# A new order of work on every engine in two stages of a decoder, a dropped clamp, and two maxima moved to TensorE

**Profile.** The page is one execution under the profiler, slowest core; times in us unless marked ns, Lnnn a source line. Parts: engine busy times, 40 slices in busy tenths (PEclk is TensorE's granted clock), DMA queues, the critical chain, the costliest instruction groups (busy, mean ns, idle before and its releaser), DMA issues. The chain is left out here.

```text
span 2940.3 us, 85155 instructions
## 1 busy us (share of the span) xinstructions
PE 2571.4 (87%) x35310; PEld 1821.1 (62%) x35332; DVE 2263.1 (77%) x4052; ACT 1418.3 (48%) x2549; POOL 475.2 (16%) x662
## 2 busy tenths in 40 slices
PE   7788888898887679999999986987599998988998
PEld 6666666676665446777676753443376776665665
DVE  3899998999999417888888774978678777871787
ACT  6667666766774102333232223544365565551454
POOL 2233223322332100000000000005400000000122
PEclk9899999999997689999999998999899999998999
DMA  2001101111101140121221024519931211112342
GB/s 85 25 11 33 54 32 40 32 48 38 40 32 40 37 182 29 51 69 54 72 65 58 30 68 154 181 67 351 295 120 58 86 58 58 61 54 93 117 128 79
DMA packets 172715, 234.23 MB, mean 80 GB/s; under 512 B 17858, under 2 KB 94018, under 8 KB 171332
## 3 DMA queue, kind: packets, MB, share of 16 engines
q1 hardware_dynamic: 172356, 229.01, 23.6%
HBM read 136.18 MB, written 92.80 MB: 78 GB/s over the span
## 5 line engine op out<-in xcount | busy, mean ns | idle before, releaser
L718 ACT ACTIVATE delta_product<-delta_line,delta_conv_w 128x256 f32<-128x256 f32 x576 | 247.3, 498 | 0.2
L1273 PE MATMUL ctxatt_banks<-ctxatt_xT,ctxatt_wq 128*128 128x256 f32 x1024 | 233.0, 381 | 2.9 <-ACT ctxatt_qT L1349 2.1
L1312 PE MATMUL ctxatt_banks<-ctxatt_wo,ctxatt_oT 128*128 128x512 f32 x512 | 228.1, 598 | 4.9 <-DVE ctxatt_norm_y L1424 4.9
L1273 PEld LDWEIGHTS ctxatt_banks<-ctxatt_xT,ctxatt_wq 128*128 128x128 f32 x1024 | 190.1, 191 | 28.6 <-ACT ctxatt_qT L1349 3.3
L944 DVE TENSOR_TENSOR delta_squares<-delta_t_sys 128x30 f32<-128x30 f32 (+14 forms) x480 | 187.5, 391 | 12.9
L947 DVE TENSOR_TENSOR delta_t_sys<-delta_t_sys,delta_squares 128x30 f32<-128x30 f32 (+14 forms) x480 | 159.3, 332 | 16.6
L1312 PEld LDWEIGHTS ctxatt_banks<-ctxatt_wo,ctxatt_oT 128*128 128x128 f32 x512 | 95.3, 191 | 115.2 <-issue 108.7
L455 POOL TENSOR_TENSOR delta_product<-delta_product 128x1024 f32<-128x1024 f32 x48 | 126.6, 2638 | 238.3 <-ACT delta_product L718 238.3
L2226 PE MATMUL wkv_banks<-decay_woT,wkv_oT 128*128 128x512 f32 x256 | 132.8, 679 | 35.4 <-DVE wkv_oT L2426 35.4
L1359 ACT ACTIVATE ctxatt_probsT<-ctxatt_banks 128x512 f32<-128x512 f32 x128 | 69.5, 594 | 188.8 <-PE ctxatt_banks L1294 188.7
L1349 ACT ACTIVATE ctxatt_qT<-ctxatt_banks 128x512 f32<-128x512 f32 x64 | 38.2, 597 | 226.8 <-PE ctxatt_banks L1273 226.8
(11 more groups left out here) (346 smaller groups left out, 6261.4 us busy)
## 6 DMA issues: line engine op xcount, KB each, us to landing
h<-ffn_hid SPq DMA_DIRECT2D x66, 256.0 KB, 2.1
ffn_hid<-h SPq DMA_DIRECT2D x6, 1536.0 KB
delta_xT<-xT SPq DMA_DIRECT2D x16, 512.0 KB, 5.2
delta_x<-x SPq DMA_DIRECT2D x16, 512.0 KB, 3.7
xT<-delta_newT SPq DMA_DIRECT2D x16, 512.0 KB, 2.9
x<-delta_new SPq DMA_DIRECT2D x16, 512.0 KB, 4.0
ctxatt_xT<-xT SPq DMA_DIRECT2D x16, 512.0 KB, 4.7
ctxatt_x<-x SPq DMA_DIRECT2D x16, 512.0 KB, 4.8
```

The source lines that it names most:

```text
L718: made = act.activation(slot(n, i)[:, j - 1, g].rearrange("p (b t) -> p b t", b=B), line[:, i, g, :, j:j + P], ACT.Copy, scale=conv_w[:, i ...
L1273: mm = pe.matmul(b_q[:, i * B * P:(i + 1) * B * P], wq[:, k, pair * P:(pair + 1) * P], xT_sb[:, n.parity, k], start=k == 0, stop=k == KB - 1)
L1312: mm = pe.matmul(b_o[:], oT[:, b, k, :], wo[:, k, :], start=k == 0, stop=k == PAIRS - 1)
```

**Starting point.**

| | us |
|---|---|
| median of 3 runs | 2945.38 (2942.61 to 2945.44) |
| the profiled execution | 2942.35, span 2940.3 |
| TensorE matmul busy | 2571.4 (87%) |
| VectorE busy | 2263.1 (77%) |
| ScalarE busy | 1418.3 (48%) |
| GpSimd busy | 475.2 (16%) |

**Reference program.**

```python
def delta_rule(q, k, v, beta):              # L0 attention, after projections and short convolutions
    # q and k are normalised by their length over each head of 32 columns
    def step(S, inp):
        q_t, k_t, v_t, b_t = inp
        pred = einsum('bhk,bhkv->bhv', k_t, S)
        S = S + b_t[..., None, None] * (k_t[..., None] * (v_t - pred)[..., None, :])
        return S, einsum('bhk,bhkv->bhv', q_t, S)

def act_fake_quant(x, clip_factor):         # L0 feed-forward: one scale for the whole tensor
    scale = sigmoid(clip_factor) * max(abs(x)) / 127
    return clip(round(x / scale), -128, 127) * scale

def wkv_step(carry, kv):                    # L1 attention: decaying average
    aa, bb, pp = carry
    k_t, v_t = kv
    p = maximum(pp, u + k_t)
    wkv_t = (exp(pp - p) * aa + exp(u + k_t - p) * v_t) / (exp(pp - p) * bb + exp(u + k_t - p) + 1e-9)
    p2 = maximum(w + pp, k_t)
    e1b, e2b = exp(w + pp - p2), exp(k_t - p2)
    return (e1b * aa + e2b * v_t, e1b * bb + e2b, p2), wkv_t
```

**Patch.** The delta rule and the decaying average get a new order of pieces on TensorE, ScalarE, VectorE and GpSimd, and on the decaying average's DMA queue; all of these lists are written out for all steps instead of looped. In the delta rule the clamp of the sums of squares at 1e-30 goes; ScalarE's square root adds 1e-30 as its bias instead. In the decaying average two tiles get a copy per half (`fresh`, `quot`) and one semaphore becomes two, so that the two halves no longer wait for each other. In the feed-forward network both GpSimd maxima over partitions become a transpose by TensorE, a reduction of the row and a copy by VectorE, and a transpose back. The weights of the decaying average are loaded one matrix per step in steps 2 to 5 of the network's second half, its vectors after the last of those steps.

```diff
 # delta rule
-        INVERT_OPS, SS_OPS = 5, 3
+        INVERT_OPS, SS_OPS = 5, 2
...
-                pipelined(sp, STEPS, 4, step, 2)
+                unrolled(sp, STEPS, 4, step)
...
-                    act.activation(root[:], ss[:], ACT.Sqrt).then_inc(rooted, 1)
+                    act.activation(root[:], ss[:], ACT.Sqrt, bias=tiny[:]).then_inc(rooted, 1)
...
                     c.did(dve.tensor_reduce(ss[:, i], squares[:, i], AX, ALU.add))
-                    if i == 1:
-                        c.settle()
-                        c.did(dve.tensor_scalar(ss[:], ss[:], 1e-30, None, ALU.max))
...
-                    c.link(dve.tensor_reduce(o_ss[:], o_squares[:], AX, ALU.add))
+                    c.did(dve.tensor_reduce(o_ss[:], o_squares[:], AX, ALU.add))
+
+                def rms_add(n):
+                    c = Chain(dve, rms, n, RMS_OPS)
+                    c.count = 1
+                    c.settle()
                     c.link(dve.scalar_tensor_tensor(o_ss[:], q_norm[:, n.parity], DD * RMS_EPS / 4, o_ss[:], ALU.mult, ALU.add))
...
                 def step(n):
-                    t1, t2, t3 = n.back(1), n.back(2), n.back(3)
+                    t1, t2, t3, t4 = n.back(1), n.back(2), n.back(3), n.back(4)
+                    if t2:
+                        mask(t2, 0)
+                        mask(t2, 1)
+                    if t1:
+                        turn_beta(t1)
...
-                pipelined(dve, STEPS, 3, step, 2)
+                unrolled(dve, STEPS, 4, step)
 # feed-forward network, first half (the second half's maximum likewise)
-                    pool.wait_ge(topped, 1)
-                    pool.partition_all_reduce(top_all[:], top[:], P, bass.bass_isa.ReduceOp.max).then_inc(topped, 1)
...
                         dve.tensor_reduce(top[:], tops[:], AX, ALU.max).then_inc(topped, 1)
-                        dve.wait_ge(topped, 2)
+                        dve.wait_ge(top_turned, 1)
+                        c.link(dve.tensor_reduce(top_row[:, P:P + 1], banks[0:1, 7, 0:P], AX, ALU.max))
+                        dve.tensor_copy(top_row[:, 0:P], top_row[:, P:P + 1].to_broadcast([1, P])).then_inc(topped, 1)
+                        dve.wait_ge(top_turned, 2)
                         dve.wait_ge(clip_done, 1)
-                        c.link(dve.scalar_tensor_tensor(x_scale[:], top_all[:], 1.0 / QMAX, clip[:, 0:1], ALU.mult, ALU.mult))
+                        c.link(dve.scalar_tensor_tensor(x_scale[:], banks[:, 7, P:P + 1], 1.0 / QMAX, clip[:, 0:1], ALU.mult, ALU.mult))
+                        dve.sem_inc(topped, 1)
...
                         for g, (k, b) in enumerate(BLOCKS):
+                            if g == 1:
+                                pe.wait_ge(topped, 1)
+                                pe.transpose(banks[0:1, 7, 0:P], top[:], ident[:]).then_inc(top_turned, 1)
+                            if g == 4:
+                                pe.wait_ge(topped, 2)
+                                pe.transpose(banks[:, 7, P:P + 1], top_row[:, 0:P], ident[0:1, 0:1]).then_inc(top_turned, 1)
+                            if g == 7:
+                                pe.wait_ge(topped, 3)
...
 # loads of the decaying average's weights
-                        if isinstance(n.index, int) and n.index == 1:
-                            decay.load(sp, decay_here)
+                        if isinstance(n.index, int) and 2 <= n.index < 6:
+                            decay.load_matrix(sp, n.index - 2, decay_here)
+                        if isinstance(n.index, int) and n.index == FSTEPS:
+                            decay.load_vectors(sp, decay_here)
...
 # decaying average
-        fresh = sb("fresh", [P, UQ, B, WT])
+        fresh = sb("fresh", [P, QUADS, UQ, B, WT])
...
-        quot = sb("quot", [P, UQ, B, WT])
+        quot = sb("quot", [P, QUADS, UQ, B, WT])
...
+        averaged = [sem(f"averaged{q}") for q in range(QUADS)]
...
                 def step(n):
-                    t1, t2, t3 = n.back(1), n.back(2), n.back(3)
-                    if t1:
-                        for i in range(3):
-                            project(t1, 0, i)
-                    if t3:
-                        turn_new(t3, 0, t1)
-                    if t1:
-                        project(t1, 1, 0)
-                    if t2:
-                        output(t2, 0)
-                        output(t2, 1)
-                    if t3:
-                        turn_new(t3, 1, t1)
-                    if t1:
-                        project(t1, 1, 1)
-                        project(t1, 1, 2)
-
-                unrolled(pe, WSTEPS, LAG, step)
+                    t1, t2, t3, t4, t5 = n.back(1), n.back(2), n.back(3), n.back(4), n.back(5)
+                    if t2:
+                        project(t2, 0, 0)
+                    if t5:
+                        turn_new(t5, 1)
+                    if t2:
+                        project(t2, 1, 0)
+                        project(t2, 0, 1)
+                        project(t2, 0, 2)
+                        project(t2, 1, 2)
+                        project(t2, 1, 1)
+                    if t3:
+                        output(t3, 0)
+                    if t4:
+                        turn_new(t4, 0)
+                    if t3:
+                        output(t3, 1)
+
+                unrolled(pe, WSTEPS, 5, step)
```

More of the change, by code:

```diff
@@ L625, in step @@
                     if t1:
+                        project(t1, 10)
+                    if t3:
+                        step_state(t3, 2)
+                    if t1:
+                        project(t1, 11)
+                    if t3:
+                        predict(t3, 3)
+                    if t1:
                         project(t1, 12)
@@ L775, in step @@
                     if t1:
+                        keep(t1, 7)
+                        first_tap(t1, 7)
+                    if t3:
+                        keep_u(t3, 2)
+                    if t1:
+                        taps(t1, 6)
+                        keep(t1, 8)
+                        first_tap(t1, 8)
+                        taps(t1, 7)
+                        keep(t1, 9)
+                        taps(t1, 8)
+                        keep(t1, 10)
+                    if t4:
+                        finish(t4, 0)
+                    if t1:
+                        first_tap(t1, 9)
                         taps(t1, 9)
-                        taps(t1, 10)
                         keep_kq(t1, 0)
+                        keep(t1, 11)
+                        first_tap(t1, 10)
+                        keep(t1, 12)
                     if t3:
@@ new lines, in step @@
+                    if t3:
+                        carry(t3, 1)
+                    if t2:
+                        to_systems(t2)
+                    if t3:
+                        miss(t3, 2)
+                    if t2:
+                        solve(t2, 0)
+                    if t4:
+                        turn_outputs(t4)
+                    if t1:
+                        join(t1, 0, 0)
+                    if t2:
+                        solve(t2, 1)
+                    if t1:
+                        join(t1, 0, 1)
@@ new lines, in step @@
+                    if t2:
+                        solve(t2, 2)
+                        solve(t2, 3)
+                        turn(t2, 2)
+                    if t4:
+                        add(t4, 0)
+                    if t2:
+                        solve(t2, 4)
+                        solve(t2, 5)
+                        solve(t2, 6)
+                    if t4:
+                        add(t4, 1)
+                        moments(t4)
+                    if t2:
+                        solve(t2, 7)
@@ new lines, in step @@
+                    if t3:
+                        carry(t3, 2)
+                    if t1:
+                        join(t1, 1, 0)
+                    if t2:
+                        solve(t2, 8)
+                    if t3:
+                        miss(t3, 3)
+                    if t2:
+                        solve(t2, 9)
+                        solve(t2, 10)
+                    if t1:
+                        join(t1, 1, 1)
+                    if t2:
+                        solve(t2, 11)
+                        solve(t2, 12)
+                        solve(t2, 13)
+                        solve(t2, 14)
@@ L1010, in step @@
+                    if t1:
+                        turn(t1, 0)
+                    if t2:
+                        from_systems(t2)
+                    if t3:
+                        carry(t3, 3)
+                    if t1:
+                        turn(t1, 1)
+                    if t2:
+                        miss(t2, 0)
+                    if t1:
+                        sum_squares(t1, 0)
+                        sum_squares(t1, 1)
                     if t3:
                         rms_sum(t3)
+                        rms_add(t3)
@@ L1573, in quantised_feed_forward @@
```

(152 more changed lines are left out.)

440 lines of the change are left out of this document (146 added, 294 removed).

**Effect.** Change in run time: -1.5%.

The changed kernel takes 2897.89 us (median of 4 runs, 2893.55 to 2906.75) against 2943.99 us before (also 4 runs by then): 46 us less, a ratio of 0.9847 with a 95% interval of 0.9829 to 0.9864. The profiled execution has a span of 2895.7 us.

A forecast was written before the change was run, and what follows sets the result against it. VectorE was taken as nearest to full in the delta rule, TensorE as busy 69.18 of 74 us in the decaying average. Terms of 41 + 11 + 7 + 1 = 60 us less gave 2885 us, range 2845 to 2925.

The forecast's parts named there:

- sum of 60 us: Whole kernel: 41 us delta rule, 11 decaying average, 7 first maximum, 1 second maximum and spread loads; faster given 0.87.
- The decaying average was put at 11 us: Decaying average: the new order fills a third of TensorE's idle time, 11 us less.
- the limit: Decaying average: TensorE busy 69.18 of 74 us, so at most 4.8 us per stretch, about 34 us over 520, can go.
- a deeper pipeline may give some back at the end: Decaying average: a pipeline one step deeper may give back some of the gain at its end; no size given.
- The delta rule was put at 41 us: Delta rule: time falls by VectorE's dropped work and the part of its idle time filled, 41 us less.
- 19 for the clamp: Delta rule: removing the clamp of 1.70 us counts 1.2 us in each of 16 steps, about 19 us.
- 22 for idle time filled by the order: Delta rule: VectorE idle about 65 us over some 850 us of steady work; a third filled gives 22 us.
- VectorE is the engine to relieve there: Delta rule: VectorE is nearest to full, busy 70.93 of 74 us and 64.80 of 73; TensorE 65.49 and 62.75.
- part of the clamp's wait may move to the next instruction: Delta rule, VectorE: the clamp probably stands behind a long GpSimd instruction, so the next instruction may inherit some wait.
- The first maximum: Feed-forward network: transposes, row reduction and copy replace the first maximum over partitions, ending near 1795.5 instead of 1803.0, 7 us less.
- The second maximum and the spread loads: Feed-forward network's second maximum and the spread loads: 1 us less together.
- The way to a slower end: Delta rule: TensorE's new list stalls on the four-state chain, 5 us in 16 steps, 80 us, about 2999 us; slower 0.08.

**Why the prediction was right in all and wrong in its parts.**

The main cause of the 46 us is the new order in the decaying average. That function alone, put into the kernel before, makes the kernel 33 us faster (ratio 0.9888, 0.9868 to 0.9908). TensorE no longer waits 2.3 us in each step of 32 us for VectorE's last product before it can project the output: in the new list a tile's output projection stands behind all six projections of the next tile, where it stood behind four. The granted clock over 400 us of the stage rises from 0.95 to 1.00, and a step takes 29.92 instead of 32.15 us. The two copies of tiles, the second semaphore and the written-out lists without the order give 5 us and leave the whole stall in place (31.8 us in 400).

The forecast was 2885 us, from 2845 to 2925, and faster; 2897.89 us was measured. That the sum of 60 us came near the 46 us was luck: its two large terms were wrong in opposite directions.

- The decaying average was put at 11 us, a third of the idle time of TensorE, which was 34 us and was named as the most that could go. The stage gave 35.6 us. Two steps failed here. One is the third: nearly all of the idle time was one wait with one cause, and the order took that wait away whole (other waits, 1.08 us in a step, came in its place). The other is the limit: the idle time gave 1.35 us in each of 16 steps, 22 us, and the busy time of the same matmuls fell by another 0.88 us in each, 14 us, for which the sum had no term. The matmuls behind the longer stalls had been slow (8.8 to 10.1 us for a group of 16 that takes 7.13 us behind a short stall), and the granted clock of 0.95 was left out. The remark that a deeper pipeline may give some back at the end didn't matter: the stage is shorter as a whole.
- The delta rule was put at 41 us, 19 for the clamp and 22 for idle time filled by the order. The changed function alone gives 6 us (ratio 0.9981, 0.9968 to 0.9995); in the profile of the whole change the stage is 8 us shorter, which is hardly more than the unchanged stage differs from profile to profile (7.4 us). The clamp alone in the old order gives 11.5 us (0.9961, 0.9947 to 0.9974), so its term was mis-sized: of 1.2 us per step 0.7 came, and 1.0 us of the clamp's time turned up as a longer wait for the square root. The 22 us for filled idle time are the step that failed outright. The order filled nothing: with the clamp alone the kernel took 2931.10 us, with the order and the written-out lists added 2938.40 us, some 7 us more. VectorE's busy time did fall, from 679 to 654 us in 735, but its idle time rose from 56 to 81 us: the new order has it wait 1.9 us in each step for the weights that GpSimd makes, and a product of 0.19 us takes 2.08 us.
- That VectorE is the engine to relieve there was right. With a quarter of the projections taken from TensorE the stage ended at 1042.5 us, with the convolution's additions cut on VectorE (which also shortens waits behind GpSimd) at 992.8, against 1044.4.
- The sentence that part of the clamp's wait may move to the next instruction was right in kind and too weak. In the changed kernel the wait behind GpSimd is found at another instruction (24.9 us in 12 steps, against 23.8 us in 14 for the clamp before). Putting that instruction and its three small neighbours back to their old place made the kernel 47 us slower than the changed one. The 1.9 us then stood at the next of the four, and the additions ahead of the subtraction that TensorE needs for its next product came to stand behind GpSimd too; TensorE stood 4.0 us per step, and what it delivered late held VectorE.
- The first maximum was put at 7 us, and its half of the network is 8.3 us shorter. VectorE has the scale 2.3 us after its first reduction, as forecast, instead of 9.8 us.
- The second maximum and the spread loads were put at 1 us; the second half of the network takes 147.1 us instead of 146.1, which two traces can't tell from no change. The tree, which isn't changed, is 4.3 us longer, and 3.3 us longer with the new decaying average alone. About 40 to 80 us after its start the granted clock is 0.82 and 0.93 where it was 0.91 and 1.00 before; why, no run shows.
- The way to a slower end, that TensorE's list stalls on the chain of states, did not come with this order. The run with the four small instructions moved shows that it was a real danger: 45 us in this one stage.

What stays open is how much of the delta rule's time comes from VectorE and GpSimd holding each other. A kernel in which GpSimd's products are done elsewhere wasn't tried. Nor was the old order of the delta rule, without the clamp, together with the new decaying average; by the two runs of the delta rule it would be some 7 us faster than the changed kernel, which is an estimate.

**What to carry to other kernels.**

Before crediting idle time to a new order, look at what it is made of: one wait that ends on the same instruction in every step can go whole if its consumer may stand further back in its engine's list, while here idle time in crumbs around a busy engine didn't go at all. Run the parts of a change alone: the clamp without the new order of its stage was the better of the two. When an engine's list changes, check what follows each long GpSimd instruction on VectorE, and how far the instruction is that another engine waits for. A stall of TensorE in every step can cost more than its length: here 1.35 us of idle time per step went together with 0.88 us of busy time.

**What the runs showed of the hardware.**

VectorE and GpSimd held each other. In the delta rule of the changed kernel, first GpSimd's and then VectorE's instruction, the two from one timeline:

```profile
712.81 2.36 POOL L457 TENSOR_TENSOR delta_product<-delta_product 128x1024 f32<-128x1024 f32 x1 [8.38 <-ACT delta_product L722]
713.01 2.36 DVE L949 TENSOR_TENSOR delta_squares<-delta_t_sys 128x168 f32<-128x168 f32 x1
```

The same product of 168 columns takes 0.33 us without GpSimd at work; here it ended 0.2 us after GpSimd's. The convolution's additions, with two inputs from SBUF, behave so (3.04 us behind the start of a GpSimd product, 1.16 us where the addition started first), and so does the clamp, with one (2.03 us beside a GpSimd product of 2.35 us and ending with it; 1.02 us at its shortest). GpSimd is held too: its product of 32 columns took 1.12 us beside VectorE's addition and 0.27 us without it. Not every instruction is held: VectorE's masks, which read one input from PSUM, ran at their usual 0.65 us beside a GpSimd product of 2.36 us, and a reciprocal with one input from SBUF took its usual 0.35 us beside one of 2.35 us. The Trainium skill says in "GPSIMD Engine Reference", section Specifications, that GpSimd shares its SBUF interfaces with VectorE and contends with VectorE instructions that have two SBUF inputs or run in a performance mode that uses two ports. The trace agrees for two inputs (2.36 us instead of 0.33); which mode the clamp ran in, no run shows.

The first GpSimd maximum over partitions of the kernel before stood 9.1 us in "issue" before its 0.38 us; the second, 171 us later, began 0.1 us after the reduction it needed. The Trainium skill, in "GPSIMD Engine Reference", section Instruction dispatch, puts about 6 us on the first call of a freshly loaded GpSimd routine; the trace has 9.1 us before the first call and none before the second, and doesn't show what fills them.

The granted clock over 400 us of the decaying average was 0.95 to 0.98 of the 2.4 GHz level in the four profiles of the old order, with 30.2 to 33.3 us of stalls before the output projection in them. It was 1.00 in the profiles of the new order in the changed kernel and of that function alone, where these stalls are gone.
